# The second attention layer's context load issued three steps earlier, and the last batch's moments taken once

### What does this kernel compute?

```python
def _L1_xattn_ref(query, context, Wq, Wkv, Wout, mask):
    scale = 1.0 / np.sqrt(d)
    q = query @ Wq.T
    k, v = jnp.split(context @ Wkv.T, 2, axis=-1)
    ...
    scores = jnp.einsum('bqha,bkha->bqkh', q, k) + mask[None, :, :, None]
    attn = jax.nn.softmax(scores * scale, axis=2)
    out = jnp.einsum('bqkh,bkha->bqha', attn, v).reshape(b, q_len, d)
    return out @ Wout.T

x = x + _L0_xattn_ref(_layernorm(x, axis=-1), ctx_1024, ...)
x = x + _L0_ffn_ref(_layernorm(x, axis=-1), ...)
x = x + _L1_xattn_ref(_layernorm(x, axis=-1), ctx_1024, L1_xattn_Wq, L1_xattn_Wkv, L1_xattn_Wout, mask_SxS2_fk0)
x = x + _L1_ffn_ref(_layernorm(x, axis=-1), ...)
```

### Which lines change?

The load's place in the loop, and one call fewer.

In the second layer GpSimd's loop now has the load for batch b+2 ahead of all else in step g = 0 of turn b; before, it was in step g = 3 of the same turn. The load's own waits (on the key and value products of batch b) are as they were. The first layer's `context` calls stay at g = 3. Besides, VectorE's loop in the second layer no longer takes the moments of batch 7: the feed-forward's phase takes them itself, with the function at the end of this section, before and after.

```diff
@@ GpSimd's loop
                             if t == late:
                                 deviation(len(parts) - 2)
+                            if g == 0 and 0 <= b and b + 2 < B and not first:
+                                load_turned(b + 2)
                             if g == 1:
...
-                            if g == 3 and b + 2 < B:
-                                if first:
-                                    context(b + 2, 0)
-                                    context(b + 2, 1)
-                                elif b >= 0:
-                                    load_turned(b + 2)
+                            if g == 3 and b + 2 < B and first:
+                                context(b + 2, 0)
+                                context(b + 2, 1)
                             if g == 0 and b >= 2:
                                 next_deviation(b - 2)
@@ VectorE's loop
-                            if g == 3 and b >= 1:
+                            if g == 3 and b >= 1 and (first or b < B):
                                 next_moments(b - 1)
```

### What did one profiled run look like?

One profiled execution on the slowest core, in us unless ns is written; L12 is line 12 of the kernel. 1 busy time (PEld: TensorE's weight loads), 2 busy tenths in 40 slices (PEclk: granted clock), 3 DMA queues, 4 the chain that ended last, 5 costly groups with the idle time before them and its releaser, 6 DMA issues. The chain is left out here.

```text
span 654.3 us, 14773 instructions
## 1 busy us (share of the span) xinstructions
PE 545.6 (83%) x5314; PEld 466.1 (71%) x5314; DVE 366.3 (56%) x1134; ACT 365.1 (56%) x863; POOL 176.0 (27%) x271
## 2 busy tenths in 40 slices
PE   2899999999882299999999976799988998867636
PEld 2777878888671199999999975578777777745525
DVE  3776666667755511222321125687866867837795
ACT  2778878787752033322332234678877877726463
POOL 2123355334224321111210016303245532340000
PEclk9999999999996589999999989989999999968788
DMA  6372110112004979657565224201011101000001
GB/s 159 136 200 73 66 54 27 49 49 76 3 24 153 374 247 315 200 167 244 170 211 168 89 63 121 89 2 43 7 50 50 47 4 49 2 2 1 0 1 57
DMA packets 33514, 62.80 MB, mean 96 GB/s; under 512 B 4146, under 2 KB 24451, under 8 KB 33316
## 3 DMA queue, kind: packets, MB, share of 16 engines
q1 hardware_dynamic: 29700, 47.97, 22.5%
q0 software_dynamic: 2928, 10.75, 5.9%
q10 hardware_dynamic: 816, 3.15, 1.2%
HBM read 51.11 MB, written 10.75 MB: 95 GB/s over the span
## 5 line engine op out<-in xcount | busy, mean ns | idle before, releaser
L1563 ACT ACTIVATE ex_h_t<-ex_h,b_e 128x128 f32<-128x128 f32 x168 | 48.0, 368 | 125.1 <-PE ex_h L1747 125.1
L1154 PE MATMUL a_ring<-ident,w_all 112*125 112x112 f32 x768 | 103.2, 286 | 6.7 <-ACT w_all L614 6.5
L1154 PEld LDWEIGHTS a_ring<-ident,w_all 112*125 112x125 f32 x768 | 91.6, 194 | 24.0 <-issue 13.0
L622 ACT ACTIVATE w_all<-a_ring 125x448 f32<-125x448 f32 x128 | 63.0, 542 | 47.4 <-PE a_ring L1154 47.4
L1747 PE MATMUL ex_h<-ex_xg_t,w_s 128*128 128x128 f32 x672 | 79.9, 278 | 0.4 <-issue 0.4
L864 DVE CUSTOM_DVE_ANT_0 w_all<-a_s,mask_sb 112x375 f32<-112x375 f32 x128 | 65.4, 544 | 26.3 <-issue 15.4
L1747 PEld LDWEIGHTS ex_h<-ex_xg_t,w_s 128*128 128x128 f32 x672 | 78.2, 195 | 0.6 <-issue 0.6
L1766 PE MATMUL ex_y<-w_all,ex_h_t 128*128 x336 | 75.9, 379 | 0.0
L857 DVE TENSOR_REDUCE a_mx<-a_s 112x2 f32<-112x750 f32 x64 | 59.6, 931 | 28.9 <-PE a_s L1145 28.9
L614 ACT ACTIVATE w_all<-w_all,a_shift 112x375 f32<-112x375 f32 x128 | 69.7, 600 | 9.6 <-DVE a_shift L869 7.9
L1766 PEld LDWEIGHTS ex_y<-w_all,ex_h_t 128*128 128x128 f32 x336 | 62.3, 190 | 7.6
(11 more groups left out here) (297 smaller groups left out, 814.8 us busy)
## 6 DMA issues: line engine op xcount, KB each, us to landing
w_s<-in_L_ffn_W SPq DMA_DIRECT2D x18, 1024.0 KB
w_all<-in_L_ffn_W SPq DMA_DIRECT2D x8, 1024.0 KB, 11.7
ct_dram<-a_ct SPq DMA_DIRECT2D x8, 752.0 KB, 4.4
a_ct<-ct_dram POOLq DMA_DIRECT2D x8, 752.0 KB
w_s<-in_L_ffn_W ACTq DMA_DIRECT2D x3, 1024.0 KB
w_all<-in_ctx SPq DMA_DIRECT2D x8, 375.0 KB
y_slots<-ex_y_sb SPq DMA_DIRECT2D x21, 128.0 KB, 1.7
w_ud<-in_L_ffn_w SPq DMA_DIRECT2D x2, 1024.0 KB
```

The lines of the kernel that those rows point to most:

```text
L622: a.activation(et[:, t % 2, kc], bank("et", t, kc)[0:KP, 0:4 * S], ACT.Copy)\
L1154: last = nc.tensor.transpose(bank("et", t, kc)[0:KP, r * S:(r + 1) * S], es[:, t % 2, r, kc * KP:(kc + 1) * KP], ident[0:S, 0:S])
L1563: last = a.activation(h_t[:, i % 2, f], hb[i % 2][:, f * 128:(f + 1) * 128], ACT.Gelu, bias=b1_e[:, i % 2, f:f + 1])
```

### How long did it take before?

| | |
|---|---|
| time, median of 3 runs | 653.09 us (651.65 to 654.71) |
| the profiled execution | 656.07 us, span 654.3 us |
| TensorE busy | 545.6 us (83%) |
| VectorE busy | 366.3 us (56%) |
| ScalarE busy | 365.1 us (56%) |
| GpSimd busy | 176.0 us (27%) |
| second attention's loop | about 430 to 588 us of the span |

### Faster or slower?

The edit saved 1.4% of the run time.

| | before | changed kernel |
|---|---|---|
| median | 652.73 us | 643.65 us |
| range | 651.65 to 654.71 (4 runs) | 640.71 to 645.03 (4 runs) |
| ratio | | 0.9855, interval 0.9813 to 0.9897 |
| profiled execution | 656.07 us, span 654.3 us | 640.71 us, span 638.7 us |

The kernel became 9.1 us faster (1.4%; the interval allows 6.7 to 12.2 us), inside the range of the prediction. The two profiled executions lie 15.4 us apart, since that of before lies above all of its timed runs and that of after is the fastest of its own. Some of the difference lies outside the stretch that was changed: VectorE's first reciprocal of the second attention comes at 445.71 us in the one and at 441.23 us in the other. So the totals of the two pages are not to be subtracted; the stages are.

A forecast was written before the change was run, and what follows sets the result against it. The prediction took TensorE to bound the second attention's loop, standing 7.2 us for the context's load. It summed 6.9 us for the load and 0.65 us for the moments to 7.55 us, from 653.1 to about 645.6 us, range 643.0 to 649.0.

The forecast's parts named there:

- 6.9 us for the load: Second attention's loop: issuing the context's load three steps earlier regains about 6.9 of TensorE's 7.2 us of waits.
- 0.65 us for the moments: Layer's very end: dropping batch 7's moments takes 0.43 and 0.18 us off VectorE, about 0.65 us with gaps.
- TensorE sets the pace, so a wait is given back nearly whole: Second attention's loop: TensorE, busy 14.94 of 15 us without a load, has no other slack; about 6.9 us gained.
- All four waits vanish, and the transfer costs nothing elsewhere: Second attention, 440 to 565 us: four waits totalling 7.2 us vanish; transfer takes 0.18 of DMA engines in its window.
- nothing else runs there beside VectorE: Layer's end, between last addition and barrier: only VectorE's moments run, so removing them saves about 0.65 us.
- The time won turns into waits for VectorE and ScalarE, or the transfer meets the gathers, the way to no gain: Second attention: both together give about 653.5 us; chances 0.10 for within 0.5%, 0.02 for slower.

### Why was the prediction right, and which of its terms were off?

**What was measured.** The time fell from 652.73 to 643.65 us, by 9.1 us, where 7.55 us were forecast, 6.9 us for the load and 0.65 us for the moments (645.6 us, range 643.0 to 649.0). The main cause is the one forecast: TensorE no longer stands still, four times, for the context's copy. With the load moved alone, the kernel took 641.39 us beside 651.84 us; with the moments taken out alone, 652.37 us beside 651.84 us. All of the gain comes from the first half of the change.

**TensorE sets the pace, so a wait is given back nearly whole: right, and a little under.** The four waits made up 7.19 us; the four turns became 7.52 us shorter. The prediction had taken 6.9 us. In the turns with waits nothing else limited: in the changed kernel TensorE is busy for 14.8 of 15 us there. The opposite move bears it out: with the load issued one of GpSimd's steps later than before, the waits that had been there grew by 3.0 to 3.6 us each, new ones came up, and the kernel took 688.56 us.

**All four waits vanish, and the transfer costs nothing elsewhere: right.** The changed kernel has no wait of TensorE on this load. With the loads of batches 2 to 7 left out the kernel took 643.74 us, no less than with them, and its turns were as long. The lead was far more than needed: with the load issued 1.7 us earlier than before, just ahead of GpSimd's quantizing, the kernel took 643.15 us beside 650.77 us. The Trainium skill gives the general rule (DMA: Bandwidth & Descriptors, Rules for kernel authors: issue a transfer early, compute, and wait late). This case's trace agrees: 4.6 us from issue to use cost TensorE 1.70 us, 21.1 us cost it nothing.

**The moments are worth 0.65 us at the layer's end: wrong; they are worth nothing.** The step that failed is that nothing else runs there beside VectorE. GpSimd's quantizing of batch 6 ended at 587.56 us, and GpSimd was in the next phase 3.30 us later. It was 3.30 us again with the moments taken out, early load or late, though VectorE's end moved from 0.98 us behind GpSimd's to 0.34 and 0.36 us ahead of it. With the load early in both, VectorE's idle time ahead of the next phase was 3.00 us with the moments and 3.68 us without: what was saved became idle time. With the moments taken four times, the next phase came only 0.73 us later, though VectorE ended 2.5 us behind GpSimd. With batch 6's quantizing moved from GpSimd to VectorE, the stretch from batch 7's reciprocal (VectorE's, of the softmax sums) to the next phase fell from 7.92 to 6.22 and 6.10 us, in two profiles; in the second GpSimd ended 1.82 us earlier, and the stretch was 1.82 us shorter. So GpSimd's end is what counts, until VectorE is well behind it: 1.47 us behind, GpSimd's gap was still 3.30 us; 2.1 us behind, 3.42 and 3.44 us; 2.5 us behind, 4.03 us. With that quantizing on VectorE the moments did have a price, 0.13 us (6.23 against 6.10 us).

**What the prediction lacked: the clock behind a wait.** It read one profile of the kernel before, in which the granted clock stayed at 1.00 through all four turns. In three other profiles with a late load, the clock fell to 0.50 for some 3.5 us right behind one of the four waits, and that turn took 1.4 to 1.6 us more. None of the profiles with an early load has such a turn. Over four profiles with the late load and two of the changed kernel, the loop from batch 0 to batch 6 went from 124.9 to 116.3 us, 8.6 us, of which the waits account for 7.5 and the clock for about 1.1 us. So these readings give 7.5, 1.1 and 0 us, where the prediction had 6.9, 0 and 0.65 us: the 0.65 us that wasn't there made up for more than half of the clock that was left out, and that the total was close is partly luck. The Trainium skill (TensorE: Matmul & The Clock Gate, HAM oscillation — how this bites in real kernels) describes this for waits for a DMA of some 3 to 5 us: the matmuls behind such a wait start at the throttled clock. The traces agree for six of six waits of 4.7 to 8.1 us, at half clock; they also show it behind 3 of 16 waits of 1.4 to 2.1 us, shorter than those that the section speaks of.

**What stays open.** The turns show 8.6 us. By the ratios, three comparisons of an early load with the kernel before gave 9.5, 9.2 and 10.6 us (intervals 6.7 to 12.2, 7.2 to 11.3 and 8.7 to 12.3 us); their medians lie 9.1, 8.2 and 10.5 us apart. So there may be something more, of 0 to 2 us. A candidate is the last turn, 10.4, 11.9 or 13.4 us long by the clock. The longest was seen with the late load alone, but in two profiles of four, and 10.39 us was seen there too. Another is what runs ahead of the first of these turns: batch 0's reciprocal came anywhere from 440.6 to 445.7 us in the four profiles with the late load, and from 440.8 to 443.0 us in nine with an early one. These runs can't tell a cause from chance.

**The time won turns into waits for VectorE and ScalarE, or the transfer meets the gathers, the way to no gain: didn't happen.** The gathers fetch rows on GpSimd's queue at the start of the second attention. The turns fell by more than the waits, and the loads lie behind the gathers in both kernels: in the changed kernel the first of the moved loads is issued at 414.04 us, the last gather at 413.12 us, and before the change the same load came at 414.49 us.

**A version that may be faster than both.** The changed kernel with batch 6's quantizing on VectorE shortens the stretch at the layer's end by 1.7 to 1.8 us in each of three profiles. In time it was 642.45 us (beside 650.77 us) and 640.23 us (beside 650.75 us, the changed kernel in the same comparison 642.53 us); with the moments kept, 640.46 us. The intervals overlap the changed kernel's, so the gain is shown by the stretch and not by the total.

### What carries over to other kernels?

Where one engine is busy all through a stretch but for its waits on one load, the sum of those waits is about the gain from an earlier issue, and the issue needs to move only by about the longest wait and not by a whole turn. Look at more than one profile before adding up: a wait can also cost clock behind it in some executions and not in others. Work removed at the end of a phase counts only on the engine whose end the barrier follows, so compare the idle time of every engine into the next phase with and without it.
